# A column-tiled last layer in a graph network kernel, and a new order of the work around it

## The chip, the cores and the metric

The kernel runs on one core of one Trainium2 chip. The metric is the device time of one execution in microseconds (us); three timed executions are given, and one more was taken by the hardware profiler. Every row quoted below comes from that profiled execution.

## The reference

One message-passing layer with a residual and a layer norm. There are 100000 nodes with 64 features and 50000 edges, sorted by receiver.

```
edge_in   = concat([edges, nodes[receivers], nodes[senders]], -1)       # 50000 x 192
h         = relu(edge_in @ We1 + be1)                                    # 192 -> 128
new_edges = h @ We2 + be2                                                # 128 -> 64
agg       = segment_sum(new_edges, receivers, 100000)
h2        = relu(concat([agg, nodes], -1) @ Wn1 + bn1)                   # 128 -> 128
new_nodes = h2 @ Wn2 + bn2                                               # 128 -> 64
out       = layernorm(nodes + new_nodes)                                 # over 64 features, eps 1e-5
```

Senders are `src`, receivers are `dst`; all is float32. The last layer, `h2 @ Wn2 + bn2`, and what follows it are what the change touches.

## The kernel before

**Tiling.** Edges go in 98 groups of 512 (U = 4 tiles of 128), nodes in 98 halves of 1024 (two sets, w = 0 and 1, of 4 tiles of 128 nodes). Step i handles two edge groups (s = 0 and s = 1) and, 5 sub-steps behind (LAG = 5), two node halves h = 2i + s - 5. So the first five sub-steps have edges alone and the last five halves have no edges beside them. A loop over i runs on every engine with the sub-steps written out, and each engine's order is written by hand; semaphores alone tie them together. Each fp32 matmul is recorded as two instructions, so four matmuls are x8; a transpose is one.

**TensorE, in a sub-step.** `turn_group` transposes the edge rows (s = 0: L720 and L722, six transposes; s = 1: picks the receivers' rows by a matmul, L733 x12, and transposes the rest, L742). Then `new_nodes(h - 1, 1)`: last layer of set 1 of the half before (L809). Then `turn_x` (L791, four transposes of the nodes' rows into `ps_node`), the hidden layer of the edges (s = 0: L764 and, with a contraction over 64 rows, L770; s = 1: L750 to L752), `hide_x` (L801: the nodes' part of the nodes' hidden layer, eight matmuls that contract over 64 rows each, alternately the upper and the lower 64 rows of the array), `add_messages` for w = 0 (L831: windows of messages times one-hots, added to the same banks), `message_edges` (L782), `add_messages` for w = 1 (L831) and `new_nodes(h, 0)` (L809).

**L809, the last layer.** The relu output `nhid`, 128 hidden x 128 nodes, is the stationary operand; `wn2_sb`, 128 x 64, moves. The result comes out with the nodes on the partitions: `ps_new`, 128 nodes x 64 features per tile.

**VectorE, in a sub-step.** Receivers' ids are copied (L1212). `add_nodes(h - 1)`: `ps_new` plus x into `y` (L1314), plus the bias (L1318), statistics (L1322 x8, L1329 x8). Then `make_receivers_low` (s = 0, L1292) or `make_picks` (s = 1, L1286 x3), `norm_nodes(h - 1)` (subtract L1338, reciprocal L1341, multiply L1349), `make_onehots(h + 1)` (L1360, L1363, L1365) for the next sub-step, and `make_rec` (L1219), which adds the bias to the messages of this sub-step's edges.

**ScalarE** copies the transposes out of PSUM (L963, L964 or L970, L971; `node_t` L1010), applies the relus (L979 or L982 for edges, L1016 twice for nodes), takes the square root (L1031), splits the receivers' windows for the next step at the end of s = 1 (L1074), and issues stores and the edges' loads. **SyncE** issues the windows (L491, eight to a half), the ids (L460), the receivers' windows (L453) and at the end of each sub-step x (L380, two), the last behind a wait on `n_added`. **GpSimd** issues twelve indirect gathers to a step.

Of the kernel before, what the change touches and what calls it, by code (L numbers as in the profile page):

```python
# [14 lines left out]
P = 128  # L15
# [8 lines left out]
U = 4  # L24
# [4 lines left out]
def gnn_resnorm(nc, x, src, dst, edges, we1, be1, we2, be2, wn1, bn1, wn2, bn2, out):  # L29
# [49 lines left out]
    with ExitStack() as ctx:  # L79
# [59 lines left out]
        bn2_b = sb("bn2_b", [P, D])  # L139
# [45 lines left out]
        node_t = sb("node_t", [P, U * P])  # L185
        nhid = sb("nhid", [P, 2, U * P])
        y = sb("y", [P, 2, U * D])
# [110 lines left out]
        n_added = sem("n_added")  # L298
        n_biased = sem("n_biased")
# [8 lines left out]
        NWEIGHTS = 16  # L308
# [41 lines left out]
        LAST = (NPAIRS - 1 + LAG) // 2  # L350
# [68 lines left out]
        def _(sp):  # L419
# [6 lines left out]
            for w, a in ((we1_er[:, :], we1[0:2 * D, :]), (we1_es[0:D, :], we1[0:D, :]),  # L426
                         (we1_es[D:2 * D, :], we1[2 * D:3 * D, :]), (we1_rr[0:D, :], we1[D:2 * D, :]),
                         (we1_rr[D:2 * D, :], we1[D:2 * D, :]), (we1_ss[0:D, :], we1[2 * D:3 * D, :]),
                         (we1_ss[D:2 * D, :], we1[2 * D:3 * D, :]), (we2_sb[:, :], we2), (wn1_a[:, :], wn1[0:D, :]),
                         (wn1_xx[0:D, :], wn1[D:2 * D, :]), (wn1_xx[D:2 * D, :], wn1[D:2 * D, :]),  # L430
                         (wn2_sb[:, :], wn2), (be1_c[:, :], be1.rearrange("(h o) -> h o", o=1)),
                         (bn1_c[:, :], bn1.rearrange("(h o) -> h o", o=1)),
                         (be2_c[:, :], be2.rearrange("(d o) -> d o", o=1)),
                         (bn2_b[:, :], bn2.rearrange("(a d) -> a d", a=1).to_broadcast([P, D]))):
                sp.dma_start(w, a).then_inc(s_weights, 16)
# [40 lines left out]
            def fast():  # L476
# [17 lines left out]
                def load_x(h, slot, reused):  # L494
                    if reused:
                        sp.wait_ge(n_added, h - 1)
                    load_x_of_half(sp, h, slot)


                def step(i):  # L500
                    for s in range(2):
                        h = 2 * i + s - LAG
                        load_next = has_half(i, s, 1)
                        if load_next:
                            first = first_edges(h + 1)

                        if s == 0 and not (isinstance(i, int) and not 1 < i <= EPAIRS + 1):
# [12 lines left out]
                        if load_next:  # L520
                            load_x(h + 1, s, not (half_is(i, s, -1) or half_is(i, s, 0)))
# [3 lines left out]
            def general_path():  # L525
# [27 lines left out]
                def load_nodes(i, s):  # L553
                    h = 2 * i + s
                    if not is_first(i):
                        sp.wait_ge(n_hidden, 2 * h - 2)
                        sp.sem_inc(sp_passed, 1)
                        sp.wait_ge(n_added, h - 1)
# [110 lines left out]
        def _(pe):  # L669
# [125 lines left out]
            def hide_x(h, first):  # L795
# [3 lines left out]
                for u in range(U):  # L799
                    for w in range(2):  # L800
                        pe.matmul(ps_nh2[w][:, u * P:(u + 1) * P], wn1_xx[w * D:(w + 1) * D, :],  # L801
                                  node_t[w * D:(w + 1) * D, u * P:(u + 1) * P], start=(u == 0), stop=False)
# [21 lines left out]
            def fast():  # L824
# [25 lines left out]
                def step(i):  # L850
                    for s in range(2):
# [7 lines left out]
                        if has_half(i, s, -1):  # L859
                            new_nodes(h - 1, 1, False)  # L860
# [7 lines left out]
                        if nodes_too:  # L868
                            hide_x(h, first)
# [11 lines left out]
                fast_pairs(pe, step)  # L881

            def general_path():
# [27 lines left out]

                def node_halves(i):
                    for s in range(2):
# [3 lines left out]
                        hide_x(h, is_first(i) and s == 0)  # L917
# [5 lines left out]
                        for w in range(2):  # L923
                            new_nodes(h, w, is_first(i) and s == 0)
# [7 lines left out]
        def _(act):  # L932
# [73 lines left out]
            def copy_nodes(h, first):  # L1006
                act.wait_ge(n_turned, h + 1)
                if not first:
                    act.wait_ge(n_hidden, 2 * h)
                act.activation(node_t[:, :], ps_node[:, :], ACT.Copy).then_inc(node_copied, 1)  # L1010

            def relu_nodes(q, w, first):
                act.wait_ge(n_hidden, q + 1)
                if not first:
                    act.wait_ge(n_new, q - 1)
# [66 lines left out]
            def fast():  # L1082
                def step(i):
                    for s in range(2):
# [3 lines left out]
                        if edges_too and s == 0 and not is_first(i):  # L1088
                            copy_edges(i, s)
                        elif edges_too and s == 1:  # L1090
                            copy_picked(i)
                        if nodes_too:
                            copy_nodes(h, first)

                        if s == 1 and edges_too:
# [7 lines left out]
                        if has_half(i, s, -1):  # L1103
                            root_nodes(h - 1, half_is(i, s, 1))
                        if nodes_too:
                            relu_nodes(2 * h, 0, first)
                            relu_nodes(2 * h + 1, 1, first)
# [4 lines left out]
                        if s == 1 and has_edges(i + 1):  # L1112
                            halve_receivers(i + 1)

                fast_pairs(act, step, ahead=1, behind=1)
# [3 lines left out]
            def general_path():  # L1119
# [18 lines left out]
                def node_halves(i):  # L1138
                    for s in range(2):
                        h = 2 * i + s  # L1140
                        first = is_first(i) and s == 0
                        copy_nodes(h, first)
                        for w in range(2):
                            relu_nodes(2 * h + w, w, first)
# [11 lines left out]
        def _(dve):  # L1156
# [151 lines left out]
            def add_nodes(h, slot, first):  # L1308

                by_row = y[:, :, :].rearrange("p w (u d) -> p (w u) d", u=U)  # L1310
                dve.wait_ge(n_new, 2 * h + 2)
                if not first:
                    dve.wait_ge(n_centered, h)
                dve.tensor_tensor(y[:, :, :].rearrange("p w (u d) -> p w u d", u=U),  # L1314
                                  ps_new[:, :].rearrange("p (w u d) -> p w u d", w=2, u=U),
                                  xt[:, slot, :, :, :].rearrange("p u w d -> p w u d"), ALU.add).then_inc(n_added, 1)
                dve.wait_ge(n_added, h + 1)
                dve.tensor_tensor(by_row, by_row, bn2_b[:, :].unsqueeze(1).to_broadcast([P, 2 * U, D]), ALU.add)\  # L1318
                   .then_inc(n_biased, 1)
                dve.wait_ge(n_biased, h + 1)  # L1320
                for u in range(2 * U):
                    st = dve.bn_stats(stats[:, u, :], by_row[:, u, :])  # L1322
# [9 lines left out]
            def norm_nodes(h, slot, use):  # L1332
                by_row = y[:, :, :].rearrange("p w (u d) -> p (w u) d", u=U)
                result = res[:, 2 * slot:2 * slot + 2, :].rearrange("p w (u d) -> p (w u) d", u=U)
# [3 lines left out]
                dve.tensor_tensor(result, by_row, meanvar[:, :, 0:1].to_broadcast([P, 2 * U, D]), ALU.subtract)\  # L1338
                   .then_inc(n_centered, 1)
# [5 lines left out]
                parts = 2 if is_last(h) else 1  # L1345
                for k in range(parts):
                    r = slice(k * 2 * U // parts, (k + 1) * 2 * U // parts)
                    n = 2 * U // parts
                    dve.tensor_tensor(result[:, r, :], result[:, r, :],  # L1349
                                      rstd[:, r].unsqueeze(2).to_broadcast([P, n, D]), ALU.mult)\  # L1350
                       .then_inc(n_normed, 1)

            def fast():
# [15 lines left out]
                def step(i):  # L1369
                    for s in range(2):  # L1370
                        h = 2 * i + s - LAG
                        if has_edges(i):
                            note_receivers(i, s)
                        if has_half(i, s, -1):
                            add_nodes(h - 1, s, half_is(i, s, 1))
# [4 lines left out]
                        if has_half(i, s, -1):  # L1380
# [6 lines left out]
                fast_pairs(dve, step, behind=1)  # L1387

            def general_path():
# [44 lines left out]
                def node_halves(i):  # L1434
                    for s in range(2):
                        add_nodes(2 * i + s, s, is_first(i) and s == 0)
# [28 lines left out]
```

## Time and profile before

| | us |
|---|---|
| median of 3 runs | 917.01 (916.84 to 918.49) |
| the profiled execution, its own time | 916.33 |
| its span | 914.6 |
| TensorE busy | 889.2 |
| VectorE busy | 776.4 |
| GpSimd busy | 614.6 |
| ScalarE busy | 448.3 |

The span is the time from the first to the last instruction of the profiled execution, and its own time lies 1.7 us above it. A busy time is a sum of the engine's instructions, overlaps counted once; how near an engine is to setting the end is told by the chain of work that ended last, not by its busy time.

### The profile page before, as it was taken

The numbers are of one execution on the slowest core, as the hardware profiler recorded it, in microseconds if no ns is written. First come the engines' busy times: TensorE is split into PE (matmuls) and PEld (weight loads), VectorE is DVE, ScalarE is ACT, GpSimd is POOL, SyncE is SP. The second block draws the span as 40 slices with busy tenths as digits, with TensorE's granted clock in tenths as the row PEclk, the third lists the DMA queues.
The fourth block names the chain that finished last, engine by engine and source line by source line (L and its number), as shares of the span: only waits on it lengthen the run. The fifth ranks groups of instructions, "written<-read, shape, count | busy, mean of one in ns | idle before, by whom it ended". The sixth has DMA issues, their size and how long they took to land.

```text
span 914.6 us, 30436 instructions
## 1 busy us (share of the span) xinstructions
PE 889.2 (97%) x7901; PEld 803.0 (88%) x7901; DVE 776.4 (85%) x2818; ACT 448.3 (49%) x888; POOL 614.6 (67%) x604
## 2 busy tenths in 40 slices
PE   7899999999999999999999999999999999999985
PEld 6679989989989989998998998998999899899885
DVE  7348888889889888888888988988888888898887
ACT  1345545455555555554545555555555555555432
POOL 6777776777776776677677677677767777777300
PEclk9699999999999999999999999999999999999998
DMA  5578988988998988999898898989999889989763
GB/s 109 128 192 193 240 227 224 231 225 223 226 233 220 221 231 223 222 234 227 225 227 227 221 224 234 224 215 234 226 220 235 227 221 227 231 222 229 194 154 94
DMA packets 384827, 195.27 MB, mean 214 GB/s; under 512 B 186377, under 2 KB 362561, under 8 KB 384801
## 3 DMA queue, kind: packets, MB, share of 16 engines
q1 hardware_dynamic: 253447, 110.84, 51.7%
q10 hardware_dynamic: 112538, 64.83, 23.5%
q0 software_dynamic: 18816, 19.31, 10.3%
q8 instruction: 10, 0.16, 0.1%
q14 instruction: 16, 0.13, 0.0%
HBM read 143.04 MB, written 51.80 MB: 213 GB/s over the span
## 4 chain that ended last, share of the span: by engine, by line
PE 90%; DVE 5%; SPq 1%; issue 1%; DMA 1%; ACT 1%; ACTq 0%; DVEq 0%
PE ps_nh L831 20%; PE ps_new L809 17%; PE ps_nh L801 10%; PE ps_msg L782 9%; PE ps_s L733 7%; PE ps_eh L750 5%; PE ps_node L791 4%; PE ps_eh L770 3%; PE ps_eh L764 3%; PE ps_er L720 2%; PE ps_er L742 2%; PE ps_s L764 2%; PE ps_eh L752 1%; PE ps_eh L751 1%; PE ps_s L722 1%
## 5 line engine op out<-in xcount | busy, mean ns | idle before, releaser
L605 POOL DMA_INDIRECT edge_recv<-in_x,gather_ids x196 | 197.3, 1007 | 120.5 <-PE ps_s L722 68.9
L609 POOL DMA_INDIRECT sender<-in_x,gather_ids x196 | 214.7, 1095 | 59.7 <-issue 46.6
L614 POOL DMA_INDIRECT edge_recv<-in_x,gather_ids x196 | 200.6, 1023 | 60.0 <-issue 60.0
L831 PE MATMUL ps_nh<-onehot,windows 128*128 128x128 f32 x1568 | 216.3, 281 | 0.0
L831 PEld LDWEIGHTS ps_nh<-onehot,windows 128*128 128x128 f32 x1568 | 189.9, 191 | 11.9
L809 PE MATMUL ps_new<-wn_sb,nhid 128*128 128x64 f32 x1568 | 196.7, 269 | 1.3 <-ACT nhid L1016 0.7
L1016 ACT ACTIVATE nhid<-ps_nh,bn_c 128x512 f32<-128x512 f32 x196 | 134.3, 687 | 129.3 <-PE ps_nh L831 127.8
L809 PEld LDWEIGHTS ps_new<-wn_sb,nhid 128*128 128x128 f32 x1568 | 190.2, 192 | 2.3 <-ACT nhid L1016 2.2
L1314 DVE TENSOR_TENSOR y<-ps_new,xt 128x512 f32<-128x512 f32 x98 | 67.3, 686 | 62.7 <-PE ps_new L809 62.5
L1365 DVE TENSOR_TENSOR onehot<-place,in_block 128x1024 f32<-128x1024 f32 x98 | 119.8, 1223 | 0.0
L801 PEld LDWEIGHTS ps_nh<-node_t,wn_xx 64*128 64x128 f32 x1568 | 95.4, 188 | 21.8 <-issue 17.2
L801 PE MATMUL ps_nh<-node_t,wn_xx 64*128 64x128 f32 x1568 | 109.2, 279 | 3.4 <-ACT node_t L1010 3.4
L1322 DVE BATCH_NORM_STATS2 stats<-y 128x6 f32<-128x64 f32 x784 | 108.9, 212 | 3.3
L782 PE MATMUL ps_msg<-we2n,ehid 128*128 128x128 f32 x784 | 105.1, 278 | 0.7 <-ACT ehid L982 0.7
L782 PEld LDWEIGHTS ps_msg<-we2n,ehid 128*128 128x128 f32 x784 | 96.9, 195 | 0.8 <-ACT ehid L982 0.8
L1219 DVE TENSOR_TENSOR rec<-ps_msg,be2n_b 128x512 f32<-128x512 f32 x98 | 67.0, 684 | 22.4 <-PE ps_msg L782 22.4
L1329 DVE BATCH_NORM_AGGREGATE meanvar<-stats 128x2 f32<-128x6 f32 x784 | 63.1, 153 | 18.4 <-DVE stats L1322 17.0
L733 PE MATMUL ps_s<-pick,xparts 128*128 128x128 f32 x588 | 76.5, 281 | 2.1 <-ACT ehid L982 2.1
L1010 ACT ACTIVATE node_t<-ps_node 128x512 f32<-128x512 f32 x98 | 58.5, 597 | 39.4 <-PE ps_node L791 25.1
L1349 DVE TENSOR_TENSOR res<-res,rstd 128x512 f32<-128x512 f32 (+1 forms) x99 | 67.9, 687 | 10.6 <-DVE rstd L1341 0.5
L733 PEld LDWEIGHTS ps_s<-pick,xparts 128*128 128x128 f32 x588 | 70.8, 195 | 2.4 <-issue 2.4
L1031 ACT ACTIVATE std<-meanvar,eps 128x8 f32<-128x8 f32 x98 | 29.5, 301 | 84.9 <-DVE meanvar L1329 70.3
(131 smaller groups left out, 1248.5 us busy)
## 6 DMA issues: line engine op xcount, KB each, us to landing
windows<-messages SPq DMA_DIRECT2D x784, 65.0 KB
messages<-rec ACTq DMA_DIRECT2D x97, 260.0 KB
xt<-in_x SPq DMA_DIRECT2D x195, 128.0 KB
out<-res ACTq DMA_DIRECT2D x97, 256.0 KB
xwin<-in_x SPq DMA_DIRECT2D x196, 96.0 KB
rel_b<-rels SPq DMA_DIRECT2D x49, 256.0 KB
edge_recv<-in_edge_attr ACTq DMA_DIRECT2D x97, 128.0 KB
edge_recv<-in_x,gather_ids POOLq DMA_INDIRECT x392
```

What stands on the lines that cost most here:

```text
L605: pool.indirect_dma_start(out=edge_recv[:, s, u, D:2 * D], out_offset=None, in_=x, in_offset=bass.IndirectOffsetOnAxis(ap=gather_ids[:, s, ...
L609: pool.indirect_dma_start(out=sender[:, s, u * D:(u + 1) * D], out_offset=None, in_=x, in_offset=bass.IndirectOffsetOnAxis(ap=gather_ids[: ...
L614: pool.indirect_dma_start(out=edge_recv[:, s, u, D:2 * D], out_offset=None, in_=x, in_offset=bass.IndirectOffsetOnAxis(ap=gather_ids[:, s, ...
L733: pe.matmul(ps_s[:, u * P:(u + 1) * P], xparts[:, u, k, :], pick[:, k, u * P:(u + 1) * P], start=(k == 0), stop=(k == SPAN - 1))
L782: mm = pe.matmul(ps_msg[0:n, u * H:(u + 1) * H], ehid[:, s, u * P:u * P + n], we2n[:, :], start=True, stop=True)
L801: pe.matmul(ps_nh2[w][:, u * P:(u + 1) * P], wn1_xx[w * D:(w + 1) * D, :], node_t[w * D:(w + 1) * D, u * P:(u + 1) * P], start=(u == 0), s ...
L809: mm = pe.matmul(ps_new[:, (w * U + u) * D:(w * U + u + 1) * D], nhid[:, w, u * P:(u + 1) * P], wn2_sb[:, :], start=True, stop=True)
L831: mm = pe.matmul(ps_nh2[w][:, :].rearrange("p (u b r) -> p b u r", u=U, b=U)[:, b, :, :], windows[:, 1 - s, U * w + b, 0:H], onehot[:, 1 - ...
L1016: act.activation(nhid[:, w, :], ps_nh2[w][:, :], ACT.Relu, bias=bn1_c[:, 0:1]).then_inc(n_relu, 1)
L1322: st = dve.bn_stats(stats[:, u, :], by_row[:, u, :])
L1349: dve.tensor_tensor(result[:, r, :], result[:, r, :], rstd[:, r].unsqueeze(2).to_broadcast([P, n, D]), ALU.mult)\
L1365: dve.tensor_tensor(onehot[:, slot, :, :], place[:, :].unsqueeze(1).to_broadcast([P, BLOCKS, P]), in_block[:, slot, :].unsqueeze(2).to_bro ...
```

## The change

The last layer's operands change places. `wn2_sb` (128 x 64) becomes the stationary operand and `nhid` (128 x 128) moves; the result of set 0 goes to partitions 0 to 63 and that of set 1 to partitions 64 to 127 of one bank, so the two sets use the left and the right 64 columns of the array in turn. All eight matmuls of a half stand together, in the sub-step after the half's relus, and write `ps_msg`, the bank of the edges' messages. The result has the features on the partitions, so VectorE adds bias and x in that layout (`sum_nodes`, one instruction, x from `node_t`, which becomes double buffered), and TensorE transposes the sum back into `ps_new` (`turn_back`, four transposes between the messages and `add_messages` for w = 1). The statistics and the subtraction read `ps_new`, a sub-step later; `y` and its bias addition are gone.

VectorE's order in a sub-step becomes: ids, `node_stats(h - 2)`, `sum_nodes(h - 1)`, `make_onehots(h)` (before: h + 1), low part or picks, `norm_nodes(h - 2)`, `make_rec`. ScalarE splits the receivers' windows at s = 0 of the step that uses them, takes the root for h - 2 ahead of the edges' relu, and applies the second relu of a half last. SyncE issues x first in a sub-step, behind `n_turned`. One more sub-step drains the pipeline, and the bias bn2 is loaded as two columns of 64 in place of one broadcast.

```diff
-            def new_nodes(h, w, first):
-                pe.wait_ge(n_relu, 2 * h + w + 1)
-                if w == 0 and not first:
-                    pe.wait_ge(n_added, h)
+            def new_nodes(h):
+                pe.wait_ge(n_relu, 2 * h + 2)
                 for u in range(U):
-                    mm = pe.matmul(ps_new[:, (w * U + u) * D:(w * U + u + 1) * D],
-                                   nhid[:, w, u * P:(u + 1) * P], wn2_sb[:, :], start=True, stop=True)
+                    for w in range(2):
+                        mm = pe.matmul(ps_msg[w * D:(w + 1) * D, u * P:(u + 1) * P], wn2_sb[:, :],
+                                       nhid[:, w, u * P:(u + 1) * P], start=True, stop=True)
                 mm.then_inc(n_new, 1)
+            def turn_back(h, first):
+                pe.wait_ge(n_summed, h + 1)
+                if not first:
+                    pe.wait_ge(n_centered, h)
+                for u in range(U):
+                    t = pe.transpose(ps_new[:, u * P:(u + 1) * P], sum_t[:, u * P:(u + 1) * P], ident[:, :])
+                t.then_inc(n_back, 1)
...
# TensorE, in a sub-step
                         if has_half(i, s, -1):
-                            new_nodes(h - 1, 1, False)
+                            pe.wait_ge(rec_made, 2 * i + s if edges_too else EG)
+                            new_nodes(h - 1)
...
                         if edges_too:
+                            if has_half(i, s, -1):
+                                pe.wait_ge(n_summed, h)
                             message_edges(i, s)
+                        if has_half(i, s, -1):
+                            turn_back(h - 1, half_is(i, s, 1))
                         if nodes_too:
                             add_messages(i, s, 1)
-                            new_nodes(h, 0, first)
...
# VectorE
+            def sum_nodes(h, slot, first):
+                dve.wait_ge(n_new, h + 1)
+                dve.wait_ge(node_copied, h + 1)
                 if not first:
+                    dve.wait_ge(n_back, h)
+                dve.scalar_tensor_tensor(out=sum_t[:, :], in0=ps_msg[:, :], scalar=bn2_c[:, 0:1], in1=node_t[:, slot, :],
+                                         op0=ALU.add, op1=ALU.add).then_inc(n_summed, 1)
+            def node_stats(h, first):
+                dve.wait_ge(n_back, h + 1)
                 for u in range(2 * U):
-                    st = dve.bn_stats(stats[:, u, :], by_row[:, u, :])
+                    st = dve.bn_stats(stats[:, u, :], ps_new[:, u * D:(u + 1) * D])
...
                         if has_edges(i):
                             note_receivers(i, s)
+                        if has_half(i, s, -2):
+                            node_stats(h - 2, half_is(i, s, 2))
                         if has_half(i, s, -1):
-                            add_nodes(h - 1, s, half_is(i, s, 1))
+                            sum_nodes(h - 1, s, half_is(i, s, 1))
+                        if has_half(i, s):
+                            make_onehots(h, 1 - s, i - 3 + s)
                         if s == 0 and has_edges(i) and not is_first(i):
                             make_receivers_low(i)
                         if s == 1 and has_edges(i + 1):
                             make_picks(i + 1)
-                        if has_half(i, s, -1):
-                            norm_nodes(h - 1, s, i - 3)
-                        if has_half(i, s, 1):
-                            make_onehots(h + 1, s, i - 2)
+                        if has_half(i, s, -2):
+                            norm_nodes(h - 2, 1 - s, i - 4 + s)
                         if has_edges(i):
                             make_rec(i, s)
```

## Rows read from the trace of the kernel before

**Rows 1.** The page: busy time by engine; shares of the chain that ended last.
```profile
PE 889.2 (97%) x7901; PEld 803.0 (88%) x7901; DVE 776.4 (85%) x2818; ACT 448.3 (49%) x888; POOL 614.6 (67%) x604
...
PE 90%; DVE 5%; SPq 1%; issue 1%; DMA 1%; ACT 1%; ACTq 0%; DVEq 0%
```

**Rows 2.** Busy by stretch: us, PE, PEld, DVE, ACT, POOL, TensorE clock, DMA share, GB/s.
```profile
100.00:275.20 175.20, 175.20 (x1583) 158.69 (x1582) 154.24 (x561) 91.21 (x181) 126.00 (x122) 1.00 0.91 227
```

**Rows 3.** The chain that ended last, one step: start us, us, what.
```profile
504.52 0.84 PE ps_new L809 x8
505.36 0.45 PE ps_er L720 x4
505.80 0.22 PE ps_s L722 x2
...
506.86 0.44 PE ps_node L791 x4
...
508.89 0.89 PE ps_nh L801 x16
509.78 1.09 PE ps_nh L831 x8
510.87 0.89 PE ps_msg L782 x8
511.76 0.89 PE ps_nh L831 x8
...
513.50 1.35 PE ps_s L733 x12
514.84 0.46 PE ps_er L742 x4
...
516.14 0.44 PE ps_node L791 x4
516.59 1.02 PE ps_eh L750 x2
...
518.07 1.09 PE ps_nh L801 x16
519.16 1.09 PE ps_nh L831 x8
...
522.03 0.84 PE ps_new L809 x8
```

**Rows 4.** VectorE in order of time: start us, us, instruction [idle before, releaser].
```profile
512.59 0.16 DVE L1360 TENSOR_TENSOR in_block<-windows,half_base 128x8 f32<-128x8 f32 x1
...
514.00 0.68 DVE L1219 TENSOR_TENSOR rec<-ps_msg,be2n_b 128x512 f32<-128x512 f32 x1
...
516.18 0.69 DVE L1314 TENSOR_TENSOR y<-ps_new,xt 128x512 f32<-128x512 f32 x1 [1.28 <-PE ps_new L809]
516.90 0.69 DVE L1318 TENSOR_TENSOR y<-y,bn_b 128x512 f32<-128x512 f32 x1
517.63 1.11 DVE L1322 BATCH_NORM_STATS2 stats<-y 128x6 f32<-128x64 f32 x8
...
519.49 1.44 DVE L1286 TENSOR_SCALAR pick<-rel_b,spot 128x512 fp32r<-128x512 f32 x3
520.85 0.68 DVE L1338 TENSOR_TENSOR res<-y,meanvar 128x512 f32<-128x512 f32 x1
```

**Rows 5.** ScalarE in order of time, the second relu of a half.
```profile
512.70 0.69 ACT L1016 ACTIVATE nhid<-ps_nh,bn_c 128x512 f32<-128x512 f32 x1 [1.02 <-PE ps_nh L831]
```

**Rows 6.** Two lines' weight loads at the start: min/median/max ns, starts, forms.
```profile
L700 PEld LDWEIGHTS ps_new<-ident,id_rows_f x4: 217/217/217, 17.6 to 17.9; 113*128 113x128 f32 x4
...
L705 PEld LDWEIGHTS ps_eh<-ident,we_sb x1: 131/131/131, 18.0 to 18.0; 128*64 128x64 f32 x1
```

**Rows 7.** The chain after the last edges, the same line one half later.
```profile
880.80 0.61 DVE y L1314
...
887.22 0.61 DVE y L1314
```

More of the change, by code:

```diff
@@ L184, in gnn_resnorm @@
         aggt = sb("aggt", [P, 4, U * H])
-        node_t = sb("node_t", [P, U * P])
+        node_t = sb("node_t", [P, 2, U * P])
         nhid = sb("nhid", [P, 2, U * P])
-        y = sb("y", [P, 2, U * D])
+        sum_t = sb("sum_t", [P, U * P])
         stats = sb("stats", [P, 2 * U, 6])
@@ L297, in gnn_resnorm @@
         n_new = sem("n_new")
-        n_added = sem("n_added")
-        n_biased = sem("n_biased")
+        n_summed = sem("n_summed")
+        n_back = sem("n_back")
         n_stats = sem("n_stats")
@@ L495, in load_x @@
                     if reused:
-                        sp.wait_ge(n_added, h - 1)
+                        sp.wait_ge(n_turned, h - 1)
                     load_x_of_half(sp, h, slot)
@@ L505, in step @@
                             first = first_edges(h + 1)
+                        if load_next:
+                            load_x(h + 1, s, not (half_is(i, s, -1) or half_is(i, s, 0)))
                         if s == 0 and not (isinstance(i, int) and not 1 < i <= EPAIRS + 1):
@@ L557, in load_nodes @@
                         sp.sem_inc(sp_passed, 1)
-                        sp.wait_ge(n_added, h - 1)
+                        sp.wait_ge(n_turned, h - 1)
                     load_x_of_half(sp, h, s)
@@ L793, in turn_x, with hide_x @@
                 t.then_inc(n_turned, 1)
-            def hide_x(h, first):
+            def hide_x(h, slot, first):
                 pe.wait_ge(node_copied, h + 1)
@@ L868, in step @@
                         if nodes_too:
-                            hide_x(h, first)
+                            hide_x(h, 1 - s, first)
                             add_messages(i, s, 0)
@@ L916, in node_halves @@
                         turn_x(h, s, is_first(i) and s == 0)
-                        hide_x(h, is_first(i) and s == 0)
+                        hide_x(h, s, is_first(i) and s == 0)
                         for w in range(2):
@@ L922, in node_halves @@
                             mm.then_inc(n_hidden, 1)
-                        for w in range(2):
-                            new_nodes(h, w, is_first(i) and s == 0)
+                        if not (is_first(i) and s == 0):
+                            pe.wait_ge(n_summed, h)
+                        new_nodes(h)
+                        turn_back(h, is_first(i) and s == 0)
                 pairs(pe, 0, NPAIRS // 2, node_halves)
@@ L1004, in edge_groups, with copy_nodes, relu_nodes @@
                     stage_ahead(i, s)
-            def copy_nodes(h, first):
+            def copy_nodes(h, slot, first):
                 act.wait_ge(n_turned, h + 1)
                 if not first:
[L1009 to L1013, printed above, removed]
+                    act.wait_ge(n_hidden, 2 * h - 2)
+                    act.wait_ge(n_summed, h - 1)
+                act.activation(node_t[:, slot, :], ps_node[:, :], ACT.Copy).then_inc(node_copied, 1)
+            def relu_nodes(h, w, first):
+                act.wait_ge(n_hidden, 2 * h + w + 1)
                 if not first:
-                    act.wait_ge(n_new, q - 1)
+                    act.wait_ge(n_new, h)
                 act.activation(nhid[:, w, :], ps_nh2[w][:, :], ACT.Relu, bias=bn1_c[:, 0:1]).then_inc(n_relu, 1)
@@ L1092, in step @@
                         if nodes_too:
-                            copy_nodes(h, first)
+                            copy_nodes(h, 1 - s, first or half_is(i, s, 1))
+                        if has_half(i, s, -2):
+                            root_nodes(h - 2, half_is(i, s, 2))
                         if s == 1 and edges_too:
@@ L1111, in step @@
                             stage_ahead_fast(i, s)
-                        if s == 1 and has_edges(i + 1):
-                            halve_receivers(i + 1)
-                fast_pairs(act, step, ahead=1, behind=1)
+                        if nodes_too:
+                            relu_nodes(h, 1, first)
+                fast_pairs(act, step, ahead=1, behind=2)
                 for h in range(2 * LAST - LAG, NPAIRS):
@@ L1141, in node_halves @@
                         first = is_first(i) and s == 0
-                        copy_nodes(h, first)
+                        copy_nodes(h, s, is_first(i))
                         for w in range(2):
-                            relu_nodes(2 * h + w, w, first)
+                            relu_nodes(h, w, first)
                         root_nodes(h, first)
@@ L1343, in norm_nodes @@
                 dve.wait_ge(n_rstd, h + 1)
[L1345 to L1351, printed above, removed]
+                halves = ((0, 1), (1, 2)) if is_last(h) else ((0, 2),)
+                for w, v in halves:
+                    part = result[:, :, w:v, :]
+                    dve.tensor_tensor(part, part, rstd[:, :].rearrange("p (u w) -> p u w", u=U)[:, :, w:v].unsqueeze(3)
+                                      .to_broadcast([P, U, v - w, D]), ALU.mult).then_inc(n_normed, 1)
             def fast():
@@ L1379, in step @@
                             make_picks(i + 1)
-                        if has_half(i, s, -1):
-                            norm_nodes(h - 1, s, i - 3)
-                        if has_half(i, s, 1):
-                            make_onehots(h + 1, s, i - 2)
+                        if has_half(i, s, -2):
+                            norm_nodes(h - 2, 1 - s, i - 4 + s)
                         if has_edges(i):
                             make_rec(i, s)
-                fast_pairs(dve, step, behind=1)
+                fast_pairs(dve, step, behind=2)
             def general_path():
@@ L1435, in node_halves @@
                     for s in range(2):
-                        add_nodes(2 * i + s, s, is_first(i) and s == 0)
+                        sum_nodes(2 * i + s, s, is_first(i) and s == 0)
+                        node_stats(2 * i + s, is_first(i) and s == 0)
                         norm_nodes(2 * i + s, s, i)
```

40 lines of the change are left out of this document (14 added, 26 removed).

## The prediction, made before the changed kernel was run

> **What bounds the kernel now.** I read the page first, then the busy time by stretch, then the chain of waits through one step. The page gives TensorE 889.2 of 914.6 us and 90% of the chain that ended last [rows 1]. In a stretch of 175.2 us TensorE is busy all of it, at a granted clock of 1.00, the 2.4 GHz level; VectorE has 154.24 in it and GpSimd 126.00, and the DMA engines are busy for 0.91 [rows 2]. The chain shows one step, 504.52 to 522.03, 17.51 us, as TensorE work end to end [rows 3], so ten steps make the stretch and a half lasts 8.76. VectorE waits 1.28 us in each step for the last layer [rows 4]. So in the 93 halves that have edges beside them the time is what TensorE's list of a sub-step adds up to, as long as no other engine is late. The last five halves have no edges: there the chain runs on VectorE at 887.22 - 880.80 = 6.42 us a half [rows 7].
>
> **What the change does to TensorE's list.** Removed: two groups of the last layer a half, 0.84 each, so -1.68 [rows 3]. They move only 64 columns, yet cost nearly what groups with 128 moving columns do (0.89): the 128-wide weight load of each instruction sets their pace.
>
> Added, `turn_back`: four transposes; `turn_x` is the same form and takes 0.44, the transposes after L733 take 0.46. I take 0.45 [rows 3].
>
> Added, the new last layer: eight matmuls, sixteen instructions, in pairs that use different columns of the array. No row shows two column tiles side by side. The nearest is L801, whose sixteen instructions use the upper and the lower rows in turn: 0.89 when nothing else weighs on it, the time of eight full ones, so two row tiles run at once [rows 3]. If column tiles do likewise it is 0.89; if not, sixteen instructions at 0.89 / 8 = 0.11 are 1.78. I take 0.89.
>
> Added, going in and out of tiles. L801 takes 0.89 behind L770, which is row-tiled too, but 1.09 behind the full-array L752 (the second L801 row). L831, full-array, takes 1.09 right behind L801 and 0.89 behind the messages [rows 3]. So a change between full array and row tiles costs 0.20 each way. The new group has full-array work on either side (turn group, `turn_x`), so it would pay twice a half. Bounds: nothing, or 0.20 each. For nothing speaks L705, whose load of 64 columns began at 18.0, before the full-width load that started at 17.9 and lasts 217 ns had ended, but it is a single transpose and its output needs no second column tile. Its load also took 131 ns against 217 [rows 6]: the exposed load at the entry, 0.11 of the 0.20, should shrink to 0.07. I take 0.16 in and 0.20 out.
>
> The Trainium skill, TensorEngine Tiling (Array Packing), Key Properties, says that changing the tiling mode, and not just the tile, drains TensorE. The two 0.20 steps at L801 and L831 agree with it for row tiles, and no row shows it for column tiles. By that rule the change's gain is given back; without it the sum is the first rival's below.
>
> Sum for a half: -1.68 + 0.45 + 0.89 + 0.16 + 0.20 = +0.02, times 93 = +2 us.
>
> **Waits, counted from the end of the new last layer.** VectorE: the sum 0.04 later and 0.69 long, 0.03 of gap (L1314 to L1318), one-hots 1.41 (512.59 to 514.00), so 2.17; then picks 1.36 (519.49 to 520.85) and the subtraction 0.68: 4.21 [rows 4]. TensorE in s = 1: `turn_x` 0.44 + 0.20, hidden layer of the edges 1.48 (516.59 to 518.07), L801 1.09 (3.21 here, one-hots wanted), L831 1.09, messages 0.89: 5.19, where `turn_back` wants the subtraction of the half before [rows 3]. So the new waits on one-hots and on `n_centered` have 1.04 and 0.98 us to spare. Behind a waiting `turn_back` stand L831 for w = 1, the second relu and the next last layer.
>
> `make_rec` follows the messages: 5.23 to 5.91. The next last layer, which now waits for it, is wanted 0.45 + 0.89 + 0.67 after 5.19, at 7.20: 1.3 to spare. Ids (say 0.2) and statistics (1.86, 517.63 to 519.49 [rows 4]) end at 7.97, the next last layer at 8.4, so the sum is not late; even if statistics out of PSUM were dearer, 0.4 here and 0.98 at `n_centered` stand before any cost. The addition out of PSUM takes 0.69 and that out of SBUF 0.69 [rows 4], so I cost the PSUM reads at nothing. VectorE loses the bias addition, 0.69 a half, hidden under TensorE: its 7.7 a half (154.24 / 20) becomes 7.0 [rows 2, 4].
>
> The second relu starts 0.04 behind L831 and takes 0.69 [rows 5]. In front of an s = 0 last layer only 0.67 of transposes covers it [rows 3], so with the semaphore's way it is late by about 0.1, which the drain covers. Without a drain it costs 0.1 in every other half.
>
> ScalarE's split of windows moves ahead of `node_t`: relu 0.73, two copies, the split (768 wide, so at most 0.69 x 1.5 = 1.04) and the node copy, each copy at most 0.69 [rows 5], end by 3.84 after L831; `hide_x` wants it after 0.67 + 1.25 + 0.64 + 1.59 = 4.15 [rows 3]. Free, at most a tenth late.
>
> SyncE's two x loads are now issued ahead of the ids', the receivers' windows' and the eight messages' windows' DMAs instead of last, with an earlier condition (`n_turned`). That delays the eight by two issues; the one-hots that read them move from 512.59 to about 516.14 + 0.76, 4.3 us later [rows 3, 4], which hides it. DMA volume is unchanged, and GpSimd's 12.6 us a step stay under 17.5 [rows 2]. One more tiny bias load at the start: nothing.
>
> **The last five halves.** From the end of a last layer: `turn_x` 0.64, copy at most 0.04 + 0.69 + 0.05, L801 1.09, L831 1.09, `turn_back` 0.45, L831 0.89, relu 0.78, last layer 1.05: 6.8 against 6.42. That is 0.35 x 5, +2 us with the extra sub-step; the very last half loses a bias addition (0.69) and gains a transpose and the subtraction ahead of it, which I set against each other.
>
> Total +4. Against the profiled execution's own 916.33 that is 920.3; the median lies 0.7 above it, so 921.0.
>
> **Rivals.**
> 1. Column tiles cost no change of mode, or a small one (faster). For it: L705's load; against it: both row-tile transitions. Price: (-1.68 + 0.45 + 0.89) x 93 = -31.6, plus 0.1 x 47 for the relu and 0 at the end: 917.0 - 27 = 890. With half of the drains about 905. It decides as soon as both transitions together cost less than 0.30. Chance 0.30.
> 2. The column tiles don't run at once: +0.89 x 93 = +83 on the forecast, 1004. For it: they read all 128 partitions twice, row tiles don't. Chance 0.12. The Trainium skill, TensorE: Matmul & The Clock Gate, Part 3, gives 2.38 times for three column tiles and so speaks against it; no run here shows that yet.
> 3. A wait of the new order takes hold (VectorE's chain above 1.4 us beyond my sum, or windows late with the DMA engines at 0.91). At 0.3 us a half, +28: 949. Against it: the margins above. Chance 0.13.
> 4. The forecast, 921, own range 914 to 930: 0.45. It reaches below 915 if the transitions cost 0.05 less each, and to 930 if 0.05 more each.
>
> **Numbers.** About 0.2%, 1.8 us, is what the measurement can tell. Faster: 0.30 from rival 1 and 0.05 from the forecast's lower edge, 0.35. Same: 0.12, all from the forecast. Slower: 0.28 + 0.13 + 0.12 = 0.53. The range takes in rival 1 whole and rival 3 at its price, and leaves out rival 2: 889 to 950.
>
> **What would show it.** In the chain after: a last layer of about 1.05 where two of 0.84 stood, or 0.89 if rival 1 holds, 1.8 and more if rival 2 does; `turn_x` behind it at 0.64, not 0.44; `turn_back` 0.45; a step near 17.55 us. TensorE still busy throughout, VectorE's wait moved to the sum and grown from 1.28 a step to above 2. Wrong would be a step under 17.2 or over 18, or TensorE idle on `n_centered`, `onehot_made` or `n_summed`.

## The result and the profile after

The changed kernel took 928.25 us (median of 6 runs, 924.47 to 931.01) against 917.25 for the kernel before in the same comparison: a ratio of 1.0116, 95% interval 1.0096 to 1.0137. It is slower by 11 us. The profiled execution took 929.25 us, with a span of 927.5 against 914.6.

The page of the changed kernel, busy times and the shares of the chain by engine and line:

```profile
PE 879.3 (95%) x8293; PEld 758.9 (82%) x8293; DVE 708.3 (76%) x2720; ACT 437.8 (47%) x888; POOL 599.6 (65%) x604
...
SPq 63%; issue 21%; PE 12%; DVE 2%; ACT 1%; DMA 1%; ACTq 0%; DVEq 0%
SPq L492 30%; SPq L380 12%; SPq L454 8%; SPq L480 7%; PE ps_nh L840 2%; SPq L461 2%; SPq L446 2%; PE ps_nh L802 1%; PE ps_msg L783 1%; PE ps_msg L810 1%; PE ps_s L734 1%; SPq L355 1%; SPq L489 1%; DVE is_below L1203 1%; PE ps_node L792 1%
```

TensorE, 90% of the chain in [rows 1], is down to 12%. SPq, SyncE's queue of issues and register loads, has 63%, which was 1%. L492 are the messages' windows, L380 the x loads, L454 the receivers' windows, L480 the load of the windows' start rows into registers.

Two stretches of the same view as [rows 2]:

```profile
100.00:275.20 175.20, 173.79 (x1681) 150.71 (x1680) 142.12 (x544) 90.05 (x181) 121.42 (x122) 1.00 0.89 227
275.20:450.40 175.20, 170.62 (x1637) 147.70 (x1636) 137.54 (x534) 87.34 (x177) 119.18 (x119) 1.00 0.87 222
```

TensorE was busy 175.20 of 175.20 before; now it has gaps, at the same full clock. VectorE is down from 154.24 to 138 to 142, as the bias addition is gone, and it is nowhere near the limit.

The first of each step's transposes (L721; L720 before), in order of time, shows how the steps come:

```profile
208.30 0.60 PE L721 MATMUL ps_er<-ident,edge_recv 128*128 128x128 f32 x4
225.58 0.60 PE L721 MATMUL ps_er<-ident,edge_recv 128*128 128x128 f32 x4
242.84 0.60 PE L721 MATMUL ps_er<-ident,edge_recv 128*128 128x128 f32 x4
260.44 0.60 PE L721 MATMUL ps_er<-ident,edge_recv 128*128 128x128 f32 x4
278.09 0.60 PE L721 MATMUL ps_er<-ident,edge_recv 128*128 128x128 f32 x4
```

The first steps here last 17.28 and 17.26 us, and the next 17.60 and 17.65. Of 42 steps between 100 and 850 us the shortest is 17.26, the mean 17.67 and the longest 18.40; before, they lay between 17.51 and 17.57. So the shortest steps are 0.25 us under the kernel before, which the runs below show to be TensorE's own list, and something else takes that back and more.

Where it is seen on the way to TensorE, one step of the changed kernel in order of time:

```profile
596.20 1.88 SPq L454 DMA_DIRECT2D xwin<-in_x  x4
...
601.29 0.84 ACT L1092 ACTIVATE xparts<-xwin 128x768 fp32r<-128x768 f32 x1 [1.12 <-DMA xwin<-in_x]
...
602.04 0.58 ACT L1028 ACTIVATE node_t<-ps_node 128x512 f32<-128x512 f32 x1
```

ScalarE stands 1.12 us for the receivers' windows, which SyncE issued at 596.20; the copy of `node_t` is queued behind that split, and `hide_x` starts at 602.76, 0.44 us late. Over the run, the waits of ScalarE and TensorE at this place (us in total, times, longest):

```profile
ACT xparts L1092 <- DMA xwin<-in_x: 37.9, 35, 1.7
...
PE ps_nh L802 <- ACT node_t L1028: 11.0, 21, 0.9
```

The 12.9 us between the spans split as follows, read at the second transposes (L743, L742 before) of two steps that lie 44 steps apart: up to the first 2.9 (96.88 against 93.97), over the steps 6.4 (777.43 against 771.04), and behind the last 3.6.

### The profile page after: what moved, and what is told of

It reads as the page before. It is cut to its first block, busy times and chain, and to the rows that moved or that the text cites. A ratio compares the mean times of both kernels' runs of the same rounds, so it can differ in the third digit from the quotient of the medians.

```text
span 927.5 us, 31153 instructions
## 1 busy us (share of the span) xinstructions
PE 879.3 (95%) x8293; PEld 758.9 (82%) x8293; DVE 708.3 (76%) x2720; ACT 437.8 (47%) x888; POOL 599.6 (65%) x604
## 4 chain that ended last, share of the span: by engine, by line
SPq 63%; issue 21%; PE 12%; DVE 2%; ACT 1%; DMA 1%; ACTq 0%; DVEq 0%
SPq L492 30%; SPq L380 12%; SPq L454 8%; SPq L480 7%; PE ps_nh L840 2%; SPq L461 2%; SPq L446 2%; PE ps_nh L802 1%; PE ps_msg L783 1%; PE ps_msg L810 1%; PE ps_s L734 1%; SPq L355 1%; SPq L489 1%; DVE is_below L1203 1%; PE ps_node L792 1%
## 5 line engine op out<-in xcount | busy, mean ns | idle before, releaser
L606 POOL DMA_INDIRECT edge_recv<-in_x,gather_ids x196 | 186.6, 952 | 143.1 <-PE ps_s L723 92.2
L615 POOL DMA_INDIRECT edge_recv<-in_x,gather_ids x196 | 222.8, 1137 | 61.3 <-issue 59.7
L610 POOL DMA_INDIRECT sender<-in_x,gather_ids x196 | 188.1, 960 | 59.8 <-issue 48.8
L1332 DVE SCALAR_TENSOR_TENSOR sum_t<-ps_msg,bn_c,node_t 128x512 f32<-128x512 f32 x98 | 73.6, 751 | 98.7 <-PE ps_msg L810 97.2
L802 PE MATMUL ps_nh<-node_t,wn_xx 64*128 64x128 f32 x1568 | 112.5, 283 | 12.3 <-ACT node_t L1028 11.0
L810 PE MATMUL ps_msg<-nhid,wn_sb 128*64 128x128 f32 x1568 | 107.2, 279 | 10.9 <-ACT nhid L1034 5.4
L1338 DVE BATCH_NORM_STATS2 stats<-ps_new 128x6 f32<-128x64 f32 x784 | 111.8, 215 | 1.5 <-PE ps_new L819 1.5
L810 PEld LDWEIGHTS ps_msg<-nhid,wn_sb 128*64 128x64 f32 x1568 | 83.8, 136 | 30.6 <-ACT nhid L1034 16.0
L1353 DVE TENSOR_TENSOR res<-ps_new,meanvar 128x512 f32<-128x512 f32 x98 | 66.7, 681 | 0.1
```

The lines of the kernel that those rows point to most:

```text
L606: pool.indirect_dma_start(out=edge_recv[:, s, u, D:2 * D], out_offset=None, in_=x, in_offset=bass.IndirectOffsetOnAxis(ap=gather_ids[:, s, ...
L610: pool.indirect_dma_start(out=sender[:, s, u * D:(u + 1) * D], out_offset=None, in_=x, in_offset=bass.IndirectOffsetOnAxis(ap=gather_ids[: ...
L615: pool.indirect_dma_start(out=edge_recv[:, s, u, D:2 * D], out_offset=None, in_=x, in_offset=bass.IndirectOffsetOnAxis(ap=gather_ids[:, s, ...
L810: mm = pe.matmul(ps_msg[w * D:(w + 1) * D, u * P:(u + 1) * P], wn2_sb[:, :], nhid[:, w, u * P:(u + 1) * P], start=True, stop=True)
L1338: st = dve.bn_stats(stats[:, u, :], ps_new[:, u * D:(u + 1) * D])
```

## The experiments

Steps below are read as above, from the transposes of 28 to 43 steps between 100 and 850 us. Ratios are to runs of the kernel before on the same chip.

### x_on_act: the x loads of the changed kernel issued by ScalarE

```diff
 # SyncE, in a sub-step
-                        if load_next:
-                            load_x(h + 1, s, not (half_is(i, s, -1) or half_is(i, s, 0)))
 # ScalarE, behind relu_edges and load_rows
+                        if has_half(i, s, 1):
+                            if not (half_is(i, s, -1) or half_is(i, s, 0)):
+                                act.wait_ge(n_turned, h)
+                            load_x_of_half(act, h + 1, s)
```

> The changed kernel, with the two x loads of a half issued by ScalarE behind the edges' relu instead of by SyncE. Theory A (SyncE's list of issues, 17.6 us a step, is what sets the step now, and TensorE's own list is 17.27 as in the first eight steps after 207 us): SyncE loses 2.7 us a step, every step falls to about 17.3, time 905 to 912 us against 928, and ScalarE no longer waits for the receivers' windows. Theory B (the new order of ScalarE or VectorE holds TensorE up, whoever issues): steps stay at 17.6 or above, 925 to 932 us.

911.48 us, ratio 0.9936 (0.9921 to 0.9952). Every one of 42 steps lasts 17.27 or 17.28, and the wait for the receivers' windows is gone; SyncE itself now waits 148.8 us in 94 waits for TensorE, where it waited 5.0 in 5 in the changed kernel. Theory A's time and step came out; theory B is refuted: with SyncE relieved, nothing in the new order of ScalarE or VectorE stands in TensorE's way beyond one relu. The chain of this kernel is TensorE's again (91%). One step of it (start us, us, what):

```profile
500.64 1.09 PE ps_msg L808 x16
501.74 0.59 PE ps_node L790 x4
502.33 0.43 PE ps_eh L763 x2
...
506.71 0.44 PE ps_new L817 x4
...
508.04 1.29 PE ps_s L732 x12
...
509.79 1.02 PE ps_msg L808 x16
510.81 0.59 PE ps_node L790 x4
511.41 0.86 PE ps_eh L749 x2
```

The new last layer is 1.02 (1.09 where it stood behind the relu, at s = 0), the nodes' transposes behind it 0.59, `turn_back` 0.44.

### full_array: the same without column tiles

```diff
-                for u in range(U):
-                    for w in range(2):
-                        mm = pe.matmul(ps_msg[w * D:(w + 1) * D, u * P:(u + 1) * P], wn2_sb[:, :],
-                                       nhid[:, w, u * P:(u + 1) * P], start=True, stop=True)
+                for u in range(U):
+                    mm = pe.matmul(ps_msg[:, u * P:(u + 1) * P], wn2_sb[:, :],
+                                   nhid[:, 0, u * P:(u + 1) * P], start=True, stop=True)
```

The diff is against x_on_act, and `wn2_sb` holds the weights twice, side by side. This kernel leaves out the last layer of set 1: its half of `ps_msg` gets the result of set 0, so the output is not the layer's. It serves for the durations alone.

> As x_on_act, but the last layer is four full-array matmuls of set 0 alone (the weights stand twice side by side), so its output for set 1 is that of set 0: eight instructions of 128 columns with no column tile. Its step against that of x_on_act tells what the tiles cost going in and out. Theory of the prediction (0.16 + 0.20 a half, 0.72 a step): 17.3 falls to 16.55, some 34 us less than x_on_act, if nothing else binds. Rival (the tiles cost nothing): the two agree within 2 us.

906.65 us, ratio 0.9884 (0.9868 to 0.9900), 4.8 us under x_on_act, steps 17.01 to 17.54. Neither number came out: TensorE's list is shorter, but then it waited for x, issued by ScalarE. Its chain shows both:

```profile
507.58 0.89 PE ps_msg L807 x8
508.47 0.44 PE ps_node L790 x4
508.91 0.97 PE ps_eh L749 x2
...
511.87 4.83 DMA xt<-in_x
```

Against x_on_act the group is 0.89 for 1.02 and the transposes 0.44 for 0.59: going into column tiles costs 0.13, coming out 0.15. Part of the second is no loss: L749 behind it is 0.97 here and 0.86 there, so that at s = 1 the two lines together differ by 0.04. What the tiles cost in a whole step stays open, as at s = 0 this kernel waits for x.

### split_later: the split of the windows behind the copy of node_t

```diff
 # ScalarE
                             copy_edges(i, s)
-                            halve_receivers(i)
 ...
                             copy_nodes(h, 1 - s, first or half_is(i, s, 1))
+                        if edges_too and s == 0 and not is_first(i):
+                            halve_receivers(i)
```

> The changed kernel, with ScalarE's split of the receivers' windows moved behind the copy of node_t. Theory A (SyncE's rate): the node copy is no longer held up, but SyncE still needs about 17.6 us a step, so the wait turns up elsewhere (low part, picks, one-hots): within 0.4% of 928. Theory C (the split ahead of the node copy waits for a late transfer and holds TensorE's next layer up; without it the slack of the other engines absorbs SyncE's jitter): 912 to 920 us.

918.31 us, ratio 1.0004 (0.9989 to 1.0018), steps 17.26 to 18.15, mean 17.48. That is 10 us under the changed kernel, more than theory A allowed and inside theory C's bounds: with the node copy in front, TensorE absorbs part of SyncE's lateness. But SyncE's queue still has 37% of the chain, and VectorE now waits 17.0 us in 24 waits for the messages' windows (between 200 and 800 us), so it is no full cure.

### x_last: SyncE's x loads back at the end of a sub-step

```diff
 # SyncE
-                        if load_next:
-                            load_x(...)                # ahead of the windows
 ...
                                 load_receivers(i + 1)
+                        if load_next:
+                            load_x(...)
```

> The changed kernel, with SyncE's x loads back at the end of a sub-step, behind the same condition. Theory A': the order on SyncE costs, as the receivers' windows are issued 1.3 us later and the register loads take longer behind them: register loads back at 0.53 us, time 908 to 918. Theory A (total of SyncE's list, whatever its order): no more than 3 us under 928.

919.57 us, ratio 1.0021 (1.0010 to 1.0033), mean step 17.56, SyncE 59% of the chain. The register load of the windows' starts is back at a median of 0.526 us (300 to 800 us), where the changed kernel has 0.648 and single ones of 1.25. Theory A', that the order costs, has its register loads and misses its time by 1.6 us. Theory A in its strict form, that only the sum of SyncE's issues counts, misses by 6 us: the order costs too. As more than half of its steps still lie above 17.3, the order alone isn't the cause either.

### ids_on_act: one short issue a step moved

```diff
 # SyncE
-                            if s == 0:
-                                load_places(i + 1)
 # ScalarE, behind relu_edges and load_rows
+                        if s == 0 and has_edges(i + 1):
+                            act.wait_ge(pick_made, i + 1)
+                            act.dma_start(rel_b[:, :], rels[bass.ds(i + 1, 1), :].to_broadcast([P, GROUP]))...
```

> The changed kernel with x still on SyncE, but the one load of the picks' ids a step (0.33 us to issue, some 0.58 with what stands around it) issued by ScalarE. Theory A (SyncE's list of 17.6 us a step against TensorE's 17.27): 0.58 less is just enough, most steps 17.3, 911 to 915 us. Theory D (it is the x loads themselves, their size or their place, that hurt, and not the sum of issues): 920 or more.

909.23 us, ratio 0.9910 (0.9897 to 0.9924): the fastest kernel of all, 19 us under the changed one and 8 us under the kernel before. All 43 steps lie at 17.26 to 17.28. x stands where the change put it; one issue of 0.33 us less a step was enough. Theory A has the step, and its time (911 to 915) is missed by 2 us; theory D is refuted.

### before_more_issues: SyncE's list of the kernel before made longer

```diff
-                    sp.dma_start(xwin[:, u, ...], rows_u).then_inc(xwin_in, 16)
+                    for lo, hi in ((0, 64), (64, P)) if u < 2 else ((0, P),):
+                        sp.dma_start(xwin[lo:hi, u, ...], rows_u[lo:hi, :]).then_inc(xwin_in, 16)
```

> The kernel before, with two of the four loads of the receivers' windows issued as two halves of 64 partitions each: the same bytes, 1.04 us more of issuing on SyncE a step. SyncE waited 0.36 us a step there (15.7 us in 43 waits), so its list was 17.16. Theory A: steps of 18.2 us, some 32 us more, 950. Rival (SyncE's issues are hidden, as the prediction took it): within 2 us of the kernel before.

1001.51 us, ratio 1.0904 (1.0877 to 1.0931), mean step 19.38. The direction is theory A's, the size far above it: the same bytes in six issues take

```profile
567.20 3.68 SPq L455 DMA_DIRECT2D xwin<-in_x  x6
```

against 1.88 for four, so 1.80 a step and not 1.04; and the mean step grew by 1.86, in steps that lie between 17.51 and 21.55. SyncE has 65% of the chain, and its waits on TensorE are down from 15.7 us in 43 to 4.0 in 4. All that was added came through. The kernel before thus had next to nothing to spare on SyncE, though its recorded waits there were 0.36 us a step.

### before_x_on_act and before_ids_on_act: SyncE relieved in the kernel before

```diff
 # before_x_on_act: ScalarE, at the end of a sub-step
+                            act.wait_ge(n_added, h)
+                            load_x_of_half(act, h + 1, s)
```

> The kernel before, with the x loads issued by ScalarE. Its steps were 17.52 us by TensorE's list alone, so relieving SyncE gives nothing: within 2 us of the kernel before. If SyncE had been a bound there too: under 912 us.

1332.04 us, ratio 1.4509 (1.4470 to 1.4549). It doesn't answer its question. ScalarE issued x at 507.05, right ahead of its use, and TensorE waited for the landing (chain, us):

```profile
507.84 4.97 DMA xt<-in_x
```

So the shorter relief, the ids' load issued by ScalarE as in ids_on_act, was tried there:

> The kernel before with the ids' load of a step issued by ScalarE, as in ids_on_act. Theory A (TensorE's list of 17.52 us a step bounds that kernel, SyncE's is as long as that or shorter): the same within 2 us of 917. If SyncE were the bound there too, it would fall by some 12 us.

916.44 us, ratio 0.9977 (0.9965 to 0.9989), steps 17.51 to 17.57 as before. TensorE's list sets the kernel before; relieving SyncE, worth 19 us in the changed kernel, is worth 1.5 here.

### tiles_together, w1_behind, w1_behind_ids and w1_behind_mix: column tiles next to row tiles

tiles_together puts `new_nodes` between the full-array part of the edges' hidden layer and the row-tiled matmuls. The three others also move the messages of set 1 behind the next turn group, and differ in who issues x:

```diff
 # TensorE, tiles_together
-                            new_nodes(h - 1)            # ahead of turn_x
 ...
+                            hide_received(i, s)         # L763, or hide_picked at s = 1
+                            new_nodes(h - 1)
+                            hide_sent(i, s)             # row-tiled
                             hide_x(h, 1 - s, first)     # row-tiled
 # w1_behind and the two others, besides
                             turn_group(i, s)
+                            add_messages(i, 1 - s, 1)   # of the half before
```

In all four, VectorE makes the sum behind the one-hots. In the last three, ScalarE also applies the second relu of a half in the next sub-step, ahead of the copy of `node_t`, and splits the receivers' windows behind that copy.

> x_on_act with the column-tiled group put right ahead of the row-tiled matmuls (behind L763 at s = 0, behind L751 at s = 1), the sum behind the one-hots on VectorE, and the x of s = 1 issued at the start of that sub-step. TensorE then leaves the full array once a half and returns once. If going from column to row tiles costs what going from full array to row tiles does (0.20), the 0.15 behind the column tiles is saved: steps of 16.97, 14 us less than x_on_act, 897. If it costs both (0.35), steps stay at 17.27 and the time at 911.

968.68 us, ratio 1.0554 (1.0540 to 1.0569), steps 18.64, and neither 16.97 nor 17.27. The last layer had covered ScalarE's copies of the turned edges; without it TensorE waits for them:

```profile
506.91 0.48 ACT recv_t L992
...
507.40 0.60 ACT edge_recv_t L993
...
508.05 1.12 PE ps_eh L749 x2
...
509.63 1.02 PE ps_msg L813 x16
```

> The column-tiled group next to the row-tiled matmuls, as in tiles_together, but with the messages of set 1 added behind the next turn group, so that they cover ScalarE's copies and the second relu; x of s = 0 issued by ScalarE, x of s = 1 by SyncE. tiles_together lost 1.37 us a step against 17.27 by waits for the copies, though its tiles cost 0.13 in, 0.20 to the row tiles and 0.20 out. With the copies covered: steps of 16.97, 895 to 900 us. If the copies and the relu are still late: 17.3 or more, 912 and above.

1052.60 us, ratio 1.1461 (1.1433 to 1.1489). The x of s = 0, issued by ScalarE, landed late:

```profile
508.08 6.51 DMA xt<-in_x
```

> w1_behind, whose x loads from ScalarE landed 6.5 us after their issue and stopped TensorE, with x back on SyncE and the ids' load on ScalarE as in ids_on_act. TensorE's list should be 16.97 us a step, SyncE's is 17.24 by ids_on_act, where it waited for nothing: steps of 17.24, 908 to 911, the same as ids_on_act. Rival (another wait of the order w1_behind): steps above 17.5.

911.61 us, ratio 0.9929 (0.9916 to 0.9942), steps 17.42, between the two expectations. x is in time, and still the step is longer than 17.27 (chain):

```profile
504.11 0.44 PE ps_node L794 x4
...
504.55 0.70 PE ps_eh L762 x2
...
515.18 1.02 PE ps_msg L812 x16
516.20 1.09 PE ps_nh L804 x16
```

From column tiles to row tiles L804 pays its 0.20 again, as from the full array, and the nodes' transposes are 0.44 again, so the exit price was saved. But L748 takes 0.97 for 0.86, and L762 0.70 where x_on_act has 0.43. The second is a wait on ScalarE, whose copy of the turned edges ends right ahead of L762's weight load:

```profile
503.90 0.59 ACT L985 ACTIVATE edge_recv_t<-ps_er 128x512 f32<-128x512 f32 x1
504.54 0.30 PEld L762 LDWEIGHTS ps_eh<-edge_recv_t,we_er 128*128 128x128 f32 x2 [0.24 <-ACT edge_recv_t L985]
```

The load follows the end of that copy by 0.05 to 0.07 in each of 43 steps, where x_on_act has 0.52 or more between them. So at s = 0 the copies are not covered in this order, and 0.27 of the 0.45 a step that are missing to 16.97 is this wait.

> w1_behind_ids with the x of s = 1 issued by ScalarE at the start of that sub-step, 9 us ahead of its use. SyncE's list is then 15.8 us, so TensorE's 16.97 sets the step: 895 to 900 us. Rival (these x loads land late too, or ScalarE's copies wait behind the issue): steps above 17.3.

913.83 us, ratio 0.9950 (0.9937 to 0.9962), median step 17.45, the rival's step: SyncE waits 100.1 us in all for TensorE and doesn't matter, so the 17.4 is the order of TensorE's list with its wait for ScalarE's copy, which is there as in w1_behind_ids (0.05 to 0.07 in all 43 steps). The 16.97 that I had added up was not reached by any order tried, and none tried it with the copies covered at s = 0.

## Why the prediction was right, and where its steps were not

The time (928.25 in 889 to 950) and the direction (slower, 0.53) came out, but for the most part not for the forecast's reasons. Two of its steps missed, with opposite signs.

- **The sum for a half, +0.02.** Measured -0.12: the step fell from 17.52 to 17.27 wherever nothing else held it, 11 us over 44 steps. Column tiles do run at once: sixteen instructions in 0.89 plus the entry, rival 2 is out (the Trainium skill, TensorE: Matmul & The Clock Gate, Part 3, has column tiles side by side as well, and the trace agrees). `turn_back` was 0.44 for my 0.45. The transitions cost 0.13 and 0.15, not 0.16 and 0.20, so the terms themselves come to -0.07. The rest lies in the neighbours, which I had left as they were. L749 is 0.86 for 1.02 [rows 3], 0.11 of it behind the slower transposes. L732 is 1.29 for 1.35 and L763 0.43 for 0.51, and both are as short in full_array, so they don't come from column tiles. The 0.51 was a short wait that I had read as TensorE's work. In the kernel before, the weight load of L764 follows the end of ScalarE's copy by 0.05 in all 43 steps; the new last layer takes longer and covers the copy (the first two lines in order of time, the third from the chain):

```profile
506.47 0.59 ACT L964 ACTIVATE edge_recv_t<-ps_er 128x512 f32<-128x512 f32 x1
507.11 0.30 PEld L764 LDWEIGHTS ps_eh<-edge_recv_t,we_er 128*128 128x128 f32 x2
...
507.30 0.51 PE ps_eh L764 x2
```

- **The price of the mode's change.** The rule of the Trainium skill (TensorEngine Tiling (Array Packing), Key Properties) agrees with the trace for column tiles too: the change shows as 0.13 and 0.15. A sub-step s = 1, from the start of L733 (L732) to the next turn group, lasts 9.40 before, 9.18 in x_on_act and 9.00 in full_array: the mode's change took back 0.18 of 0.40, about half of what the new order gave there, and not all of it. For TensorE's list this is rival 1 in its mild form: both transitions together cost 0.28, and its "With half of the drains about 905" stands beside the 909 of ids_on_act.
- **"As long as no other engine is late", and SyncE's x loads "which hides it".** This is the step that decided the sign, and it failed. I looked at when the windows are wanted and never added up SyncE's list, which fills nearly the whole step: before_more_issues shows that 1.8 us more on it lengthen a step by 1.86. With TensorE down to 17.27 and x issued first, SyncE sets most steps at 17.3 to 18.4. It is the mechanism of rival 3 (a wait of the new order, 0.13), but through SyncE's rate and the receivers' windows. I had named late windows only for full DMA engines, and their share fell, from 0.91 to 0.89 and 0.87.
- **ScalarE's split: "free, at most a tenth late".** I counted ScalarE's work and not what it waits for. The split waits up to 1.7 us for SyncE's transfer with the node copy queued behind it; split_later gives 10 us of the 11 back.
- **The waits on VectorE** (`n_summed`, `n_centered`, the one-hots) had the room I gave them: none shows in the step of x_on_act's chain above. The relu late in every other half is there, and it is not covered by the drain: L808 starts 0.1 behind the end of the turn group and then takes 1.09 for 1.02, so that at s = 0 next to nothing of the gain is left, 8.09 for 8.11.
- **The last halves.** I had 6.8 against 6.42; they come 6.82 apart (896.78 and 903.60 at L810). With the very end the tail cost 3.6 us, not 2. The start cost 2.9 in the changed kernel and under 1 in x_on_act and ids_on_act, so that goes with SyncE's list as well.

Without SyncE's share the sum is TensorE's -11 and the tail's +3: 909, which is ids_on_act's time. My 921 was near only because a gain of 11 us and a loss of some 19 were both left out.

What stays open: why the register load of the windows' starts takes up to 1.25 us in the changed kernel. In the kernel before it has a median of 0.526, and 5 of 98 are over 0.55. It goes with the order on SyncE (x_last has it back at 0.526), but it doesn't follow GpSimd's gathers or the statistics in any way that I could read, and ids_on_act has a median of 0.694 (300 to 800 us) with every step at 17.27, so that it may in part be time in which SyncE had nothing to do.

## What to carry to other kernels

Add up the issuing engine's list per step, register loads too, like that of a compute engine, above all when the bound engine is about to get faster: recorded waits of 0.36 us a step did not mean that SyncE had 0.36 to spare. Then, before judging a change, relieve that engine by one issue: one load of 0.33 us moved to another queue turned a loss of 1.2% into a gain of 0.9%. And an operation that is removed from between a transfer or a copy and its use was also its cover: moving the last layer away from the copies cost 57 us, and issuing x right ahead of its use in the kernel before 415.

## What the runs showed of the hardware that was not expected

- Two column tiles of 64 that read the same 128 partitions run at once: sixteen instructions of 128 columns in 1.02 us with the entry.
- A line's own duration depends on what stands ahead of it: L749 (L750 before) is 1.02 in the kernel before, 0.97 in full_array and 0.86 in x_on_act, with the same matmul. And the chain can count a short wait as work: L762 and its like are 0.43 when their operand was copied early, 0.51 or 0.70 when their weight load starts 0.05 behind the end of the copy.
- Halving a transfer's partitions doesn't make its issue cheaper: six issues, four of them of 64 partitions, took 3.68 us, four of 128 took 1.88.
- x issued by ScalarE landed 3.2 to 7.3 us after the issue in the steps where TensorE waited for it: 3.2 to 5.2 in before_x_on_act, 4.8 to 5.0 in full_array, 6.0 to 7.3 in w1_behind.
- The fused sum took 0.75 us (73.6 us in 98) where the plain addition took 0.69 [rows 4].
